# Transposed scores five steps behind the scores, contexts turned two units later, and the second round's sparse scores in two parts

**Profile.** The page is one execution under the profiler, slowest core; times in us unless marked ns, Lnnn a source line. Parts: engine busy times, 40 slices in busy tenths (PEclk is TensorE's granted clock), DMA queues, the critical chain, the costliest instruction groups (busy, mean ns, idle before and its releaser), DMA issues.

```text
span 251.4 us, 4824 instructions; the slowest of 8 cores (248.6 to 251.4 us)
## 1 busy us (share of the span) xinstructions
PE 234.3 (93%) x1799; PEld 137.3 (55%) x1799; DVE 182.8 (73%) x391; ACT 146.6 (58%) x326; POOL 81.1 (32%) x224
## 2 busy tenths in 40 slices
PE   7999999999998999799899999899999889698965
PEld 2536666766664468453255555354555544677645
DVE  6499668666750367657999589589869999963666
ACT  2505557556657116233899999899999546315012
POOL 4300005000000030300465666656666479020240
PEclk9999999999999799999979999799999999999999
DMA  5820000000000000000000000000000000000000
GB/s 77 261 93 3 0 3 1 3 1 3 3 0 0 3 0 0 0 3 1 0 1 3 1 3 0 0 3 0 5 0 3 0 1 3 0 0 3 0 0 21
DMA packets 1654, 3.13 MB, mean 12 GB/s; under 512 B 352, under 2 KB 1248, under 8 KB 1632
## 3 DMA queue, kind: packets, MB, share of 16 engines
q1 hardware_dynamic: 1632, 2.83, 4.4%
HBM read 2.70 MB, written 0.13 MB: 11 GB/s over the span
## 4 chain that ended last, share of the span: by engine, by line
PE 57%; DVE 15%; ACT 14%; issue 7%; POOL 4%; DMA 2%; POOLq 1%; SPq 0%; DVEq 0%; ACTq 0%
PE low L553 14%; PE sbank L529 12%; PE pv L587 10%; ACT junk L795 8%; ACT pT L742 4%; PE sbank L488 4%; PE sbank L699 3%; DMA x<-in_x 2%; PE low L623 1%; PE sbank L661 1%; PE pv L570 1%; PE low L711 1%; PE pv L496 1%; PE pv L573 1%; PE low L646 1%
## 5 line engine op out<-in xcount | busy, mean ns | idle before, releaser
L900 DVE TENSOR_REDUCE mpad<-sbank 128x2 f32<-128x1024 f32 x64 | 77.6, 1221 | 29.0 <-PE sbank L529 28.6
L742 ACT ACTIVATE pT<-low 128x512 f32<-128x512 f32 x128 | 69.6, 593 | 39.0 <-PE low L553 38.5
L553 PE MATMUL low<-qp,kx 32*128 32x256 f32 x512 | 88.9, 405 | 1.8 <-ACT pT L742 1.8
L529 PE MATMUL sbank<-kx,qm 32*128 32x512 f32 x256 | 73.1, 643 | 0.1
L553 PEld LDWEIGHTS low<-qp,kx 32*128 32x128 f32 x512 | 59.1, 187 | 11.5 <-ACT pT L742 5.1
L488 PE MATMUL sbank<-warm 128*128 128x512 bf16 x156 | 44.4, 404 | 1.9 <-POOL warm L373 1.4
L795 ACT ACTIVATE junk<-E,cand 128x512 bf16<-128x512 f32 x62 | 44.5, 723 | 2.4 <-POOL cand L402 1.4
L587 PE MATMUL pv<-pT,vp 128*32 128x256 f32 x512 | 36.5, 407 | 1.5 <-DVE ctxt L877 1.5
L529 PEld LDWEIGHTS sbank<-kx,qm 32*128 32x128 f32 x256 | 21.1, 186 | 23.0 <-issue 18.7
L488 PEld LDWEIGHTS sbank<-warm 128*128 128x128 bf16 x156 | 13.4, 102 | 25.2 <-issue 14.3
L587 PEld LDWEIGHTS pv<-pT,vp 128*32 128x32 f32 x512 | 14.2, 114 | 18.6 <-issue 11.0
(11 more groups left out here) (204 smaller groups left out, 272.3 us busy)
## 6 DMA issues: line engine op xcount, KB each, us to landing
w_B<-in_B SPq DMA_DIRECT2D x1, 896.0 KB, 11.6
row_pack<-in_rows SPq DMA_DIRECT2D x1, 704.0 KB, 8.3
w_A<-in_A SPq DMA_DIRECT2D x1, 576.0 KB, 9.9
x<-in_x SPq DMA_DIRECT2D x2, 128.0 KB, 3.3
w_first<-in_first SPq DMA_DIRECT2D x1, 206.0 KB, 5.6
out<-x_out SPq DMA_DIRECT2D x2, 64.0 KB, 1.6
colp<-in_colp SPq DMA_DIRECT2D x1, 0.5 KB, 11.4
own_at<-in_own_at SPq DMA_DIRECT2D x1, 1.0 KB, 10.2
```

What stands on the lines that cost most here:

```text
L529: last = pe.matmul(sbank[n % 2][:, c, :], qm[g][lines, tokens], kx[K_OF[g]][lines, :], start=True, stop=True)
L553: last = pe.matmul(low[:, item % ST_BANKS, kt % 2 * HALF:(kt % 2 + 1) * HALF], kx[K_OF[g]][lines, kt * P:(kt + 1) * P], qp[u % 2][lines, : ...
L742: act.activation(pT[u % 2][:, j, 2 * a:2 * a + 2, :], low[:, n % ST_BANKS, :].rearrange("p (k q) -> p k q", q=HALF), ACT.Exp, scale=SCALE) ...
L900: dve.tensor_reduce(lines[:, p % 2 * 2:p % 2 * 2 + 2, ONES_AT[g]], sbank[step % 2][:, :, :], AX.X, ALU.max, negate=True).then_inc(sem("max ...
```

**Old kernel.**

| | before |
|---|---|
| time, median of 3 runs | 256.35 us (252.93 to 256.37) |
| time of the profiled execution | 253.18 us |
| its span, slowest core (all cores 248.6 to 251.4) | 251.4 us |
| mean granted clock of that core | 0.98 |
| TensorE matmul, busy | 234.3 us (93%) |
| VectorE, busy | 182.8 us (73%) |
| ScalarE, busy | 146.6 us (58%) |
| GpSimd, busy | 81.1 us (32%) |

**Task.**

```python
x = x + attn_a(layernorm(x))          # softmax(q k / sqrt(8)) v, 16 heads, then a 128x128 projection
x = x + ffn(layernorm(x))             # 256 of 512 tokens routed, 128 -> 512 -> 128, gelu
x = x + attn_b(layernorm(x))          # below
x = x + ffn(layernorm(x))

# attn_b(src):
dense = softmax(q k / sqrt(8)) v @ out_proj_w.T + out_proj_b
Q, K, V = src @ Qp_w.T + Qp_b, src @ Kp_w.T + Kp_b, src @ Vp_w.T + Vp_b     # Q, K: 64 wide
aw = softmax(Q K / sqrt(64))                      # 512 x 512
sparse = the 102 largest of each row of aw, normalised by their sum, times V
fused = sig * dense + (1 - sig) * sparse
x1 = layernorm(src + fused); return layernorm(x1 + relu(x1 @ ff1.T + b) @ ff2.T + b)
```

**Change tried.**

`LAG` goes from 6 to 5, `PV_STEPS` from (10, 11) to (9, 10) and `CONTEXT_UNITS` from 3 to 2. The value projections of both rounds move from step 0 to step 5, and the bias to step 12. In round B the two sparse projections become one matmul with 128 packed columns in front of the dense projections; the scores of sparse tiles 0 and 1 are made before step 0, those of tiles 2 and 3 at step 1 (before: all four at step 1). VectorE's top-8 pieces begin at step 6 instead of 2; the tests lie at steps 1 to 31, two a step, instead of 2 to 30, and wait for the exponentials of their own tile alone.

```diff
--- before.py
+++ after.py
@@ -48,10 +48,10 @@
 TH = T // 2
 ITEMS = 2 * PAIRS
 ST_BANKS = 3
-LAG = 6
-PV_STEPS = (10, 11)
+LAG = 5
+PV_STEPS = (9, 10)
 TURN_STEP = 4
-CONTEXT_UNITS = 3
+CONTEXT_UNITS = 2
 TURNS = UNITS + CONTEXT_UNITS
 TINY = -2.0 ** -126
 EPS = 1e-5
@@ -75,10 +75,11 @@
 START = LIFT * 2.0 ** -126
 PASSES = 2 * (SEQ - KEEP) - SEQ + 1.5
 
-FIRST_TOP, LAST_TOP = 2, 40
-FIRST_TEST, LAST_TEST = 2, 31
+FIRST_TOP, LAST_TOP = 6, 40
+FIRST_TEST, LAST_TEST = 1, 32
+VALUES_IN, BIAS_IN = 5, 12
 RAMP_WARM = (0, 1, 1, 1, 1, 1)
-WARM = {"start": 14, "first": 4, "step": 2, "end": 3, "context": 2, "norm": 10, "F1": 14, "sparse_qk": 4, "sparse": 10, "L1": 24}
+WARM = {"start": 14, "first": 4, "step": 2, "end": 3, "context": 2, "norm": 10, "F1": 14, "sparse_qk": 2, "sparse": 10, "L1": 24}
 
 
 
@@ -126,7 +127,8 @@
         wo = {k: weight(f"wo_{k}") for k in "AB"}
         w1, w2 = weight("W1"), weight("W2", FT)
         ff1, ff2 = weight("ff1T"), weight("ff2T", FT)
-        wqp = [weight("QpT"), weight("KpT")]
+        at = PLACES["QpT"][1]
+        wqp = w_pack["B"][:, at:at + 2 * R]
         wvp = weight("VpT")
         mask_q, mask_k = weight("mask_q"), weight("mask_k")
         col_q = {k: weight(f"col_q{k}") for k in "AB"}
@@ -217,7 +219,7 @@
 
         wide = [sbank[n // 2][:, n % 2, :] for n in range(4)]
         out_bank = [stb[0], stb[1], pv[:, :], wide[0]]
-        score_bank = [stb[0], stb[1], misc, pv[:, :]]
+        score_bank = [pv[:, :], misc, stb[0], stb[1]]
         half_bank = [misc, pv[:, :]]
         proj_bank = [stb[0], stb[1]]
 
@@ -256,7 +258,7 @@
 
         def sparse_sides():
 
-            out = {0: [("project_v", "B"), ("sparse_v", "B")], 1: [("sparse_scores", "B")]}
+            out = {1: [("sparse_scores", 1)], VALUES_IN: [("project_v", "B"), ("sparse_v", "B")], BIAS_IN: [("bias", "B")]}
             for n in range(TOP_PIECES):
                 step = FIRST_TOP + n * (LAST_TOP - FIRST_TOP) // TOP_PIECES
                 out.setdefault(step, []).append(("top", n))
@@ -269,7 +271,7 @@
                 for n, name in enumerate(("least", "ties", "last_kept")):
                     out.setdefault(LAST_TEST + 2 * n + b, []).append((name, b))
                 out.setdefault(LAST_TEST + 6 + b, []).append(("sparse_keep", (b,)))
-            out[ROUND_END + 3] = [("context_turn", ("B", 0))]
+            out.setdefault(ROUND_END + 3, []).append(("context_turn", ("B", 0)))
             out.setdefault(max(TURN_AT), []).append(("sparse_keep", LATE))
             return out
 
@@ -277,7 +279,7 @@
         VALUES_AT = {first + PER_UNIT * u: (u, a) for a, first in enumerate(PV_STEPS) for u in range(UNITS)}
         TURN_AT = {TURN_STEP + PER_UNIT * v if v < UNITS else
                    PV_STEPS[-1] + 2 + PER_UNIT * (v - CONTEXT_UNITS): v for v in range(TURNS)}
-        SIDES = {"A": {0: [("project_v", "A"), ("setup", "A")], ROUND_END + 3: [("context_turn", ("A", 0))]},
+        SIDES = {"A": {VALUES_IN: [("project_v", "A")], BIAS_IN: [("setup", "A")], ROUND_END + 3: [("context_turn", ("A", 0))]},
                  "B": sparse_sides()}
         LAST = {k: max(max(TURN_AT), max(SIDES[k])) + 1 for k in "AB"}
 
@@ -303,9 +305,11 @@
             normalise("A")
             for k in "AB":
                 piece("turn", k)
+                if k == "B":
+                    piece("sparse_qk", k)
                 piece("project_qk", k)
                 if k == "B":
-                    piece("sparse_qk", k)
+                    piece("sparse_scores", 0)
                 attention(k, core, piece)
                 if k == "A":
                     for h in range(2):
@@ -467,6 +471,7 @@
                 elif name == "turn" and k == "B":
 
                     pool.wait_ge(sem("x_ffn1"), T)
+                    pool.wait_ge(sem("xn_B"), T)
                     pool.tensor_tensor(rest[:, :, :], x[:, :, :], bc(rows["be2"]), ALU.add).then_inc(sem("rest_L2"), 1)
 
             run(core, piece)
@@ -617,8 +622,14 @@
                 elif name == "project_qk":
                     if k == "A":
                         pe.wait_ge(sem("w_first"), DMA)
+                    else:
+                        take("misc", ("sp_q", 1), ("sp_k", 1))
                     for h in range(2):
                         pe.wait_ge(sem(f"xnT_{k}"), h + 1)
+                        if k == "B":
+                            last = pe.matmul(misc[:, tokens_of(h)], wqp, xnT[k][:, tokens_of(h)], start=True, stop=True)
+                            if h:
+                                last.then_inc(sem("sp_proj"), 1)
                         for j in range(2):
                             last = pe.matmul(stb[j][:, tokens_of(h)], w[k][:, j, :], xnT[k][:, tokens_of(h)],
                                              start=True, stop=True)
@@ -627,22 +638,18 @@
                 elif name == "project_v":
                     take("pv", ("v_ready", ROUND[k] + 1))
                     token_product(pv, xnT[k], w[k][:, 2, :], "v_proj")
-                elif name == "sparse_qk":
-                    take("misc", ("sp_q", 1))
-                    take("pv", ("sp_k", 1))
-                    for j, bank in enumerate((misc, pv)):
-                        pe.matmul(bank[0:R, :], wqp[j], xnT["B"][:, :], start=True, stop=True
-                                  ).then_inc(sem("sp_proj"), 1)
-                    keep_warm(wide[0], WARM["sparse_qk"])
                 elif name == "sparse_scores":
-                    pe.wait_ge(sem("sp_q"), 1)
-                    pe.wait_ge(sem("sp_k"), 1)
-                    pe.wait_ge(sem("q_low"), 4)
-                    pe.wait_ge(sem("q_high"), 4)
-                    pe.wait_ge(sem("k_in"), 4)
-                    take("misc", ("sp_exp", T))
-                    take("pv", ("sp_exp", T))
-                    for i in range(T):
+                    if k == 0:
+                        keep_warm(wide[0], WARM["sparse_qk"])
+                        pe.wait_ge(sem("sp_q"), 1)
+                        pe.wait_ge(sem("sp_k"), 1)
+                        take("pv", ("sp_exp", 1))
+                        take("misc", ("sp_exp", 2))
+                    else:
+                        pe.wait_ge(sem("q_low"), 4)
+                        pe.wait_ge(sem("q_high"), 4)
+                        pe.wait_ge(sem("k_in"), 4)
+                    for i in tiles_of(k):
                         pe.matmul(score_bank[i], qkT[:, 0, i * P:(i + 1) * P], qkT[:, 1, :], start=True, stop=True
                                   ).then_inc(sem("sp_score"), 1)
                 elif name == "sparse_v":
@@ -785,12 +792,11 @@
                     act.wait_ge(sem("w_in"), DMA * W_DMAS)
                     act.activation(qkT[:, 0, :], misc[0:R, :], ACT.Identity, bias=colp[:, 0:1]).then_inc(sem("sp_q"), 1)
                 elif name == "sparse_scores":
-                    sparse_exp(0)
-                    sparse_exp(1)
+                    sparse_exp(k)
                 elif name == "test":
 
-                    act.wait_ge(sem("sp_exp"), T)
                     n, b = k
+                    act.wait_ge(sem("sp_exp"), BIT_TILES[b] + 1)
                     act.wait_ge(sem("cand_ready"), 2 * n + b + 1)
                     act.activation(junk[:, b, :], E[:, BIT_TILES[b], :], ACT.Sign, bias=cand[:, b:b + 1], scale=-LIFT,
                                    accum_out=signs[:, b:b + 1]).then_inc(sem("test_done"), 1)
@@ -999,10 +1005,10 @@
 
                 tiles = slice(2 * h, 2 * h + 2)
                 dve.wait_ge(sem("sp_score"), 2 * (h + 1))
-                if h == 0:
+                if h:
                     dve.tensor_reduce(smax[:, 0, tiles], low[:, 0:2, :], AX.X, ALU.max).then_inc(sem("sp_max"), 2)
                 else:
-                    for i in (2, 3):
+                    for i in tiles_of(h):
                         dve.tensor_reduce(smax[:, 0, i:i + 1], score_bank[i], AX.X, ALU.max
                                           ).then_inc(sem("sp_max"), 1)
                 dve.wait_ge(sem("sp_max"), 2 * (h + 1))
@@ -1076,9 +1082,9 @@
                 elif name == "project_qk":
                     low_queries(k)
                 elif name == "sparse_qk":
-                    dve.wait_ge(sem("sp_proj"), 2)
+                    dve.wait_ge(sem("sp_proj"), 1)
                     dve.wait_ge(sem("w_in"), DMA * W_DMAS)
-                    dve.tensor_scalar(qkT[:, 1, :], pv[0:R, :], colp[:, 1:2], None, ALU.add).then_inc(sem("sp_k"), 1)
+                    dve.tensor_scalar(qkT[:, 1, :], misc[R:2 * R, :], colp[:, 1:2], None, ALU.add).then_inc(sem("sp_k"), 1)
                 elif name == "project_v":
                     values(k)
                 elif name == "setup":
@@ -1114,13 +1120,12 @@
                         dve.scalar_tensor_tensor(dst[:, i, :], out_bank[i][:, 0:D], gate[:, 2, i:i + 1], sum_[:, i, :],
                                                  ALU.mult, ALU.add).then_inc(sem(f"x_ffn{k[1]}"), 1)
                 elif name == "sparse_scores":
```

(7 more changed lines are left out.)

**Forecast.** TensorE was taken to bound the first round, ScalarE the second, VectorE its tail. About -1 us and -3.6 us gave -4.6 from 256.35 us, with perhaps 0.5 more from the clock: 251.3 us, range 247.0 to 255.5.

**Outcome.** The edit cost 13.3% of the run time.

| | before | after |
|---|---|---|
| time, median | 255.44 us (4 runs) | 288.5 and 289.2 us (see below) |
| ratio, 95% interval | | 1.133 (1.117 to 1.148) |
| span of the least disturbed core of the profiled execution | 248.6 us (clock 1.000) | 280.2 us (clock 0.976) |
| TensorE busy, on that core | 230.9 us | 264.9 us |
| VectorE busy, on that core | 182.8 us | 183.2 us |

Two further executions after, of 345.4 and 345.9 us, in which TensorE was at half clock on two cores through nearly all of round A, are left out of the ratio, while the median of all four, 317.31 us, holds them.

What follows compares the result with a forecast made beforehand.

Steps and rivals of the forecast that it cites:

- the first sum, of round A: First attention round: one ramp and one drain step fewer, one full step more, about -2.0 us; about -1 us left after the value projection.
- The count of steps: First attention round: TensorE's 46.70 us middle holds 26 steps of 1.80 us; ramp step 1.93, drain step about 1.9.
- The queries that come late: Second round: VectorE, holding top-k pieces, delivers queries late, ScalarE idles 1 us in each of eight units: 258 us; slower 0.06.
- The clock: TensorE: a shorter pause, and a clock that falls less there, may add 0.5 us of gain.
- The sparse part: Second round: packed projection and two early scores bring the first test 3.7 us earlier; round total, lag included, about -3.6 us.
- the last test: Second round, ScalarE: about -4 us before the first exponential, then +3.1 us of added work; last test about 1 us earlier.
- what follows it: Second round's tail, bound by VectorE: one score maximum 1.2 us, one context 0.4 and about 1 us of backlog less, -2.6.

**Why the prediction was wrong.**

The prediction was 251.3 us (247.0 to 255.5), faster; measured were 288.5 and 289.2 us, a ratio to the kernel before of 1.133 (1.117 to 1.148).

**The main cause.** A lag of five steps put the scores and the transposed scores of one step on the same two of TensorE's four groups of 32 rows. The scores of pair n read groups `n % 2 * 2` and the next, the transposed scores of pair n the other two, and a step holds the scores of pair s and the transposed scores of pair s minus the lag. With a lag of six they used different groups and ran side by side: 0.70 beside 0.71 us for two matmuls and four. With five they ran one after the other, 0.96 and then 1.06 us from start to start for four and eight. With only the row groups of the changed kernel set apart it took 261.66 us, 27.2 us less; with only the row groups of the kernel before made the same, lag six kept, it took 291.63 us instead of 253.56, and about 28 us more even on the cores that kept their clock. The Trainium skill, "TensorE: Matmul & The Clock Gate", section "The mechanism", says that matmuls on 32x32 tiles of the array overlap and that a weight load is pulled ahead of running matmuls when it goes to another row group. The traces agree, here with tiles of 32 rows and 128 columns: starts 0.02 us apart on different groups, one behind the other on the same.

**The step that failed** was the first sum, of round A: "A lag of five takes a ramp step and a drain step away and makes one more full step: -1.93 - 1.9 + 1.80". It took the price of a full step as fixed. Measured from turn to turn, a unit of four full steps went from 7.69 to 10.43 us, 0.69 us more for each of the 27 steps: an estimate of 18.5 us for round A. In round B the same loss made TensorE the engine that sets the pace, busy for all of a stretch of 74.80 us. The price could have been doubted from the rows: a unit lasted 7.69 us before, though its four pairs of scores (1.06 us alone, as the ramp shows), four of transposed scores (1.07 alone, as the drain shows) and two of values (1.0) add up to 10.5 us. Work that takes less time than its parts is overlapped work, and the change touched the number, the lag, on whose parity the overlap hung.

**The count of steps**, in the same sum, was off as well, by far less. The 1.80 us a step came of 46.70 us taken for 26 steps; 98 matmuls of scores are on record in that stretch, four a step, so that it holds about 24.5, and the unit gives 1.92. A ramp step was to save 1.93 us and a drain step 1.9. With lag five and the rows apart, and the value projection left in the ramp, the first transposed scores came 9.36 us behind the first scores, as they had with lag six: they waited for the queries, and the ramp saved nothing. From the last step's scores to the output projection it was 15.18 us instead of 16.54, both on a core at full clock: 1.4 us saved.

**The queries that come late** were the prediction's way to the other side: about 1 us of ScalarE's idleness in each of eight units of round B, and so 258 us (251.3 and 8 would be 259.3). The mechanism exists, in both rounds and on TensorE: with lag five and the rows apart, on a core that kept its clock through round A, TensorE's weight loads waited 9.7 us for the queries, 3.6 of them in round A and 6.1 in round B. In round A the transposed scores behind each turn start 0.59 us after the scores, and a unit takes 8.33 us instead of 7.69. The lag alone, rows apart and nothing of the sparse part, cost 12.0 us (265.51 against 253.56), where the sum had -2.0 us for it in round A: on the core with full clock round A ended 4.2 us later than before.

**The clock** was foreseen as a small help, 0.5 us. It was a loss, and after the shared rows the largest. In the changed kernel with the rows apart, a core on which TensorE fell to half clock in round A's drain took 84.3 us from the first scores to the output projection, and one that kept the full clock 77.0; their spans were 259.8 and 250.5 us. Before, the falls there were shorter: 74.1 against 72.7 us. Three warm-up matmuls a step in the drain kept the granted clock at 1.00 and took 3.2 us off the kernel (258.44 against 261.66); they cost 3.2 us themselves against a core that kept its clock without them (80.2 against 77.0 us).

**The sparse part** was foreseen, lag included, at about -3.6 us for round B, from a first test 3.7 us earlier. With lag six and the sparse part alone, the first test came 4.2 us earlier against the end of round A, and the kernel took 250.16 us against 253.56: -3.4 us. The total held, its parts less well, and so in part by luck. On cores that kept the clock in round A's drain, the last test came 2.1 us earlier behind round A's projection where 1 was foreseen, and what follows it took 1.5 us less where the sum had 2.6. With lag five and the rows apart the first was 2.0 us and the second 0.5.

Taken together: the sparse part gives 3.4 us, lag five with its rows apart costs 12.0, and their sum, +8.6, is near the +8.1 of both at once (261.66 against 253.56); the shared rows add 27. Of the 8.1 us, a core that keeps its clock through round A's drain shows 1.9 (250.5 against 248.6 us); the rest goes with the clock, which falls there on seven of eight cores, on one of them only at the very end, and on some of them again near the end of round B.

**What to carry to other kernels.**

Where matmuls of 32 rows share the array, write down for each engine step which row groups its matmuls read, and see whether a pipeline depth, an unroll or an interleave decides it; a change of such a number by one can undo the overlap while every instruction stays as fast. Before pricing a step, add up its parts as they run alone: where the sum is more than the step lasts, the overlap is part of the price and needs a reason to survive. An overlap that hangs on the parity of a lag is best kept by computing the row group from the lag. And where a clock may fall, compare cores of one execution that kept it and that lost it: what a remedy gives back can be less than what the fall cost, as the remedy has a price of its own.

**What the runs showed of the hardware.**

- Matmuls of 32 rows on different row groups, issued one behind the other by the same engine and belonging to different products, start 0.02 us apart. The busy time of each group does not rise when the overlap is lost (on core 5, scores 72.0 us before and 71.3 after, transposed scores 88.5 and 77.9); the engine's total rises (230.9 to 264.9 us).
- A TensorE that is recorded busy can still fall to the half clock. With the lag five and the rows apart, in the 20 us around round A's drain, the granted clock was 0.57 on a core with 18.13 us recorded busy, whose longest idle stretch in front of a matmul there was 0.72 us, and 1.00 on another core of the same execution with 17.53 us. It fell between 76 and 78 us: scores and transposed scores had come together up to 73.4 us, and behind them only transposed scores, values and turns were left.
- The cores of one kernel fall into few spans by where the clock fell: after, most took about 280, 286 or 344 us. The last had TensorE at 0.50 from 30 to 160 us while it was recorded busy for 127.57 of 130 us; the clock had fallen between 20 and 21 us, right behind the first transposed scores, and came back only at 163 to 164 us, at the end of round A. With the rows apart and the rest of the change kept, one core fell at the same place but was back at 1.00 by 24 us; the kernel that had the warm-up matmuls in the drain as well showed the same on one core. The kernels with lag six, and the one with lag five but the value projection left in the ramp, did not fall there in the traces kept. Whether the ramp with the value projection moved out of it sets the fall off, and the shared rows keep it from ending, was not tried.
